# Zeroing a buffer in 47 pieces through a scan, four layer-norm columns made by ScalarE at its end, and one semaphore per shared weight

**Trace summary.** One profiled execution on the slowest core, in us unless ns is written; L12 is line 12 of the kernel. 1 busy time (PEld: TensorE's weight loads), 2 busy tenths in 40 slices (PEclk: granted clock), 3 DMA queues, 4 the chain that ended last, 5 costly groups with the idle time before them and its releaser, 6 DMA issues. The chain is left out here.

```text
span 1620.1 us, 21635 instructions
## 1 busy us (share of the span) xinstructions
PE 1466.9 (91%) x6308; PEld 640.0 (40%) x6309; DVE 1139.5 (70%) x1679; ACT 976.4 (60%) x1528; POOL 531.1 (33%) x342
## 2 busy tenths in 40 slices
PE   5678988889979899999999788899999999999899
PEld 2334434434434344444444343332333333244344
DVE  7989999999986222222223857789999999548975
ACT  3999999999933001111111542477878878868764
POOL 0679788688950710000003655605000000000000
PEclk7899989989989999999999899899999999999999
DMA  5202102002572565357524625354232332120344
GB/s 180 70 21 57 48 21 72 20 23 70 181 246 101 194 135 196 129 193 262 201 91 142 214 93 160 113 189 118 72 88 76 81 83 76 53 104 1 70 110 120
DMA packets 133478, 181.30 MB, mean 112 GB/s; under 512 B 46451, under 2 KB 80627, under 8 KB 132387
## 3 DMA queue, kind: packets, MB, share of 16 engines
q1 hardware_dynamic: 111878, 132.48, 27.7%
q0 software_dynamic: 6624, 23.14, 4.7%
q10 hardware_dynamic: 14912, 24.89, 4.6%
HBM read 109.29 MB, written 54.92 MB: 101 GB/s over the span
## 5 line engine op out<-in xcount | busy, mean ns | idle before, releaser
L265 POOL TENSOR_TENSOR m_hs<-m_hs,m_C 128x1024 f32<-128x1024 f32 x128 | 302.3, 2379 | 76.1 <-DVE m_hs L476 75.5
L1811 DVE TENSOR_REDUCE a_mx<-a_s 128x2 f32<-128x1024 f32 x256 | 303.2, 1218 | 33.1 <-PE a_s L1925 29.7
L476 DVE TENSOR_TENSOR_SCAN m_hs<-m_dA,m_d 128x512 f32<-128x512 f32 x256 | 293.7, 1200 | 9.4 <-PE m_d L622 8.5
L622 PE MATMUL m_d<-ident_sb,m_dBuT 128*128 128x128 f32 x1024 | 161.3, 289 | 30.8 <-DVE m_hs L476 23.2
L622 PEld LDWEIGHTS m_d<-ident_sb,m_dBuT 128*128 128x128 f32 x1024 | 115.7, 145 | 159.4 <-DVE m_hs L476 86.0
L371 ACT ACTIVATE m_dA<-m_dt,m_negA 128x512 f32<-128x512 f32 x256 | 168.1, 710 | 6.3 <-DVE m_hs L476 4.4
L1249 PE MATMUL e_gu<-e_w,e_xgT 128*128 x376 | 169.2, 592 | 0.0
L349 ACT ACTIVATE m_dBuT<-m_dtuT,m_BT 128x512 f32<-128x512 f32 x241 | 157.7, 710 | 0.1
L1925 PE MATMUL a_s<-ring_sb 96*128 96x512 bf16 x512 | 150.2, 383 | 4.5 <-DVE a_mx L1811 3.1
L917 ACT ACTIVATE e_sg<-e_gu 128x256 f32<-128x256 f32 x47 | 18.0, 384 | 224.6 <-PE e_gu L1249 224.6
L637 PE MATMUL m_y<-m_hs,m_fold 128*64 128x512 f32 x512 | 143.0, 639 | 0.4 <-POOL m_hs L265 0.4
(11 more groups left out here) (335 smaller groups left out, 2449.2 us busy)
## 6 DMA issues: line engine op xcount, KB each, us to landing
e_w<-in_ex_gu SPq DMA_DIRECT2D x16, 1024.0 KB, 6.2
ring_sb<-qk_dram SPq DMA_DIRECT2D x64, 192.0 KB, 3.1
xg_dram<-zeros_sb SPq DMA_DIRECT2D x2, 6016.0 KB, 28.3
e_xg<-xg_dram ACTq DMA_DIRECT2D x47, 256.0 KB, 2.7
yg_dram<-attn_sb ACTq DMA_DIRECT2D x47, 256.0 KB, 2.0
m_C<-c_dram SPq DMA_DIRECT2D x64, 128.0 KB, 2.9
m_dt<-m_dt SPq DMA_DIRECT2D x64, 128.0 KB, 2.3
e_w<-in_ex_dn SPq DMA_DIRECT2D x16, 512.0 KB, 7.5
```

Of the source, the lines that this page charges most:

```text
L265: pool.tensor_tensor(hs[:, J % RH], hs[:, J % RH], C2[:, N % RC].unsqueeze(1).broadcast_to([P, 2, L]), ALU.mult).then_inc(s_hc, 1)
L476: dve.tensor_tensor_scan(hs[:, J % RH, h], dA[:, j % RA], pd[j % RD][:], 0.0, ALU.mult, ALU.add)\
L622: last = pe.transpose(pd[j % RD][:, t * P:(t + 1) * P], dBuT[:, N % 2, t, g], ident[:])
L1811: dve.tensor_reduce(mx[:, r % 2, h * TB + 2 * c:h * TB + 2 * c + 2], psc[c][:], AX.X, ALU.max)\
```

**Timings so far.**

| what | value |
|---|---|
| time, median of 3 runs | 1608.97 us (1603.96 to 1612.16) |
| the profiled execution: time, span | 1621.97 us, 1620.1 us |
| TensorE matmul busy | 1466.9 us (91%) |
| VectorE, ScalarE, GpSimd busy | 1139.5 (70%), 976.4 (60%), 531.1 us (33%) |
| the two stores that zero xg_dram | 6016 KB each, first issued at 425.35 us |
| last instruction of the scan stage, first of the next | 469.08, 470.11 us |

**Reference program.**

```python
x = x + tanh(g_xattn[0]) * scan_part(ctx_1024, layernorm(x))       # state scan over 512 steps, 512 channels x 16 states
h = layernorm(x)                                                   # mean and variance over the last axis, eps 1e-5
scores = sigmoid(h @ gate_w); selected = top_k(scores + bias, 2)
shared = silu(h @ shared_gate_w) * (h @ shared_up_w) @ shared_down_w
routed = sum over the 2 selected experts of weight * (silu(g) * u @ down[e]), with g, u = split(h @ gate_up[e])
x = x + tanh(g_ffn[0]) * (shared + routed)
x = x + tanh(g_xattn[1]) * cross_attention(layernorm(x), ctx_1024)  # 32 heads
x = x + tanh(g_ffn[1]) * bitlinear_ffn(layernorm(x))                # 2048 hidden
```

**Modification.** Four things are changed. (1) The two stores that zero xg_dram at the end of the scan become 47 stores, one for each slot, of 128 x 512 elements each; SyncE issues one or two behind each load of C from the fifth on. (2) Behind ScalarE's last decay of the scan, ScalarE makes the mean, the sum of squared differences and the root for tiles 0 to 3 (the first sequence, whose tiles are final long before), with VectorE adding a reciprocal and a multiplication ahead of its last gate product; the MoE stage starts with ScalarE normalising these four tiles straight away, and VectorE's statistics for them go. (3) VectorE's copies of the first four turned tiles are interleaved with the statistics of tiles 6 and 7 and the variance and columns of the second group. (4) The three loads of the shared expert's weights count on a semaphore each, and each product waits only for its own.

```diff
                 for i in range(2):
                     sp.dma_start(C2[64 * i:64 * i + 64, N % RC],
                                  c_dram[p:p + 1, 2 * q + i, :].partition_broadcast(64)).then_inc(s_c[N % RC], 16)
+                if N == RC:
+                    sp.wait_ge(s_z0, 1)
+                for j in range(zeroed(N), zeroed(N + 1)):
+                    sp.dma_start(xg_dram[j].rearrange("p (c d) -> p c d", c=2),
+                                 zeros[:].unsqueeze(1).broadcast_to([P, 2, D // 2])).then_inc(s_zero, 16)
+
+            def zeroed(N):
+                return max(N - RC, 0) * ST // (B * PAIRS - RC)
...
-            sp.wait_ge(s_z0, 1)
-            for c in range(2):
-                sp.dma_start(xg_dram.rearrange("j p d -> p j d")[:, :, c * D // 2:(c + 1) * D // 2],
-                             zeros[:].unsqueeze(1).broadcast_to([P, ST, D // 2])).then_inc(s_zero, 16)
-
         @block.gpsimd
         def _(pool):
             pool.memset(zeros[:], 0.0).then_inc(s_z0, 1)
+            pool.memset(lead[:, 2], EPS).then_inc(s_eps, 1)
...
+            act.wait_ge(s_add, E4)
+            for t in range(TB):
+                if t >= 1:
+                    act.wait_ge(s_lead, t)
+                act.activation(junk[:], x_sb[:, t], ACT.Identity, accum_out=lead[:, 0, t:t + 1]).then_inc(s_lead, 1)
+            act.wait_ge(s_lead, TB)
+            act.activation(lead[:, 0], lead[:, 0], ACT.Copy, scale=-1.0 / D).then_inc(s_lead, 1)
+            for t in range(TB):
+                act.wait_ge(s_lead, TB + t + 1)
+                act.activation(junk[:], x_sb[:, t], ACT.Square, bias=lead[:, 0, t:t + 1], accum_out=lead[:, 1, t:t + 1])\
+                    .then_inc(s_lead, 1)
+            act.wait_ge(s_lead, 2 * TB + 1)
+            act.wait_ge(s_eps, 1)
+            act.activation(lead[:, 1], lead[:, 1], ACT.Sqrt, scale=1.0 / D, bias=lead[:, 2, 0:1]).then_inc(s_lead, 1)
...
+            dve.wait_ge(s_lead, 2 * TB + 2)
+            dve.reciprocal(lead[:, 1], lead[:, 1]).then_inc(s_lead, 1)
+            dve.wait_ge(s_lead, 2 * TB + 3)
+            dve.tensor_tensor(lead[:, 0], lead[:, 0], lead[:, 1], ALU.mult).then_inc(s_lead, 1)
             gate_sum(B - 1, E4 - 1)
             add(B - 1, E4 - 1)
...
-        s_ws = sem("shared_weights_loaded")
+        s_ws = [sem(f"shared_{n}_loaded") for n in ("gate", "up", "down")]
...
-            sp.dma_start(ws1[:, :, 0:F], a["sh_gate"].rearrange("(k p) e -> p k e", p=P)).then_inc(s_ws, 16)
-            sp.dma_start(ws1[:, :, F:2 * F], a["sh_up"].rearrange("(k p) e -> p k e", p=P)).then_inc(s_ws, 16)
+            sp.dma_start(ws1[:, :, 0:F], a["sh_gate"].rearrange("(k p) e -> p k e", p=P)).then_inc(s_ws[0], 16)
+            sp.dma_start(ws1[:, :, F:2 * F], a["sh_up"].rearrange("(k p) e -> p k e", p=P)).then_inc(s_ws[1], 16)
             sp.dma_start(lower[:], a["lower"]).then_inc(s_w, 16)
             sp.dma_start(bias[:], a["ex_bias"].partition_broadcast(P)).then_inc(s_w, 16)
             sp.dma_start(iota[:], a["iota"].partition_broadcast(P)).then_inc(s_w, 16)
-            sp.dma_start(ws2[:], a["sh_down"].rearrange("(k p) e -> p k e", p=P)).then_inc(s_ws, 16)
+            sp.dma_start(ws2[:], a["sh_down"].rearrange("(k p) e -> p k e", p=P)).then_inc(s_ws[2], 16)
...
-            pool.wait_ge(s_zero, 32)
+            pool.wait_ge(s_zero, 16 * ST)
...
-            root(0)
-            normalise(0)
+            for t in range(TB):
+                act.activation(xn[:, t], x_sb[:, t], ACT.Identity, scale=lead[:, 1, t:t + 1], bias=lead[:, 0, t:t + 1])\
+                    .then_inc(s_xn, 1)
             root(1)
...
-            statistics(0, 1, 2, 3)
-            variance(0)
-            columns(0)
             statistics(4, 5)
-            copy_x(0, 1, 2, 3)
-            statistics(6, 7)
+            copy_x(0)
+            statistics(6)
+            copy_x(1)
+            statistics(7)
+            copy_x(2)
             variance(1)
+            copy_x(3)
+            columns(1)
             statistics(8, 9)
-            columns(1)
             copy_x(4, 5)
...
             turn_x(0, 1, 2, 3)
             logits(0)
-            pe.wait_ge(s_ws, 16 * 3)
+            pe.wait_ge(s_ws[0], 16)
             shared_block(0, 0)
             turn_x(4, 5)
             turn_logits(0)
+            pe.wait_ge(s_ws[1], 16)
             shared_block(0, 1)
             turn_x(6, 7)
             logits(1)
...
+            pe.wait_ge(s_ws[2], 16)
             for n in range(4, NB):
```

More of the change, by code:

```diff
@@ L33, with mamba @@
 LN_READY = 2 * NT + 3
-def mamba(nc, x_sb, ident, identb, tg, a, c_dram, xg_dram, zeros, s_zero):
+def mamba(nc, x_sb, ident, identb, tg, a, c_dram, xg_dram, zeros, s_zero, lead):
     G8 = 2 * E4
@@ L60, in mamba @@
         w_xp = sb("w_xp", [P, E4, RX])
+        junk = sb("junk", [P, D])
         w_dt = sb("w_dt", [R, D])
@@ L101, in mamba @@
         s_cst = sem("c_stored")
+        s_eps = sem("epsilon_set")
+        s_lead = sem("first_layer_norm_steps")
         s_d2 = [sem(f"dt_doubled{i}") for i in range(E4)]
@@ L709, with moe @@
 GR = 8
-def moe(nc, x_sb, ident, tg, a, xg_dram, yg_dram, s_zero, early, s_early, attn, s_tab, slot, wk, tab_dram, yo, s_yst):
+def moe(nc, x_sb, lead, ident, tg, a, xg_dram, yg_dram, s_zero, early, s_early, attn, s_tab, slot, wk, tab_dram, yo, s_yst):
     with ExitStack() as ctx:
@@ L921, in root @@
             def root(c):
-                act.wait_ge(s_var, c + 1)
+                act.wait_ge(s_var, c)
                 act.activation(rstd[:, c * TB:(c + 1) * TB], rstd[:, c * TB:(c + 1) * TB], ACT.Sqrt).then_inc(s_sd, 1)
             def normalise(c):
-                act.wait_ge(s_nm, c + 1)
+                act.wait_ge(s_nm, c)
                 for t in range(c * TB, (c + 1) * TB):
@@ L1020, in columns @@
                 r = rstd[:, c * TB:(c + 1) * TB]
-                dve.wait_ge(s_sd, c + 1)
+                dve.wait_ge(s_sd, c)
                 dve.reciprocal(r, r).then_inc(s_ln, 1)
@@ L2531, in build @@
         s_zero = ctx.enter_context(nc.semaphore("slots_zeroed"))
-        mamba(nc, x_sb, ident, identb, tg, a, c_dram, xg_dram, zeros, s_zero)
+        lead = ctx.enter_context(nc.sbuf_tensor("lead_sb", [P, 3, TB], F32))
+        mamba(nc, x_sb, ident, identb, tg, a, c_dram, xg_dram, zeros, s_zero, lead)
         early = ctx.enter_context(nc.sbuf_tensor("early_sb", [P, KD * T], F32))
@@ L2536, in build @@
         yo = attn[:].rearrange("p i t c -> p (i t c)")[:, (NT - 2) * D:NT * D].rearrange("p (a d) -> p a d", a=2)
-        moe(nc, x_sb, ident, tg[:, 2:3], a, xg_dram, yg_dram, s_zero, early, s_early, attn, s_tab, slot, wk, tab_dram, yo, s_yst)
+        moe(nc, x_sb, lead, ident, tg[:, 2:3], a, xg_dram, yg_dram, s_zero, early, s_early, attn, s_tab, slot, wk, tab_dram, yo, s_yst)
         mark = ctx.enter_context(nc.semaphore("first_after_moe"))
```

**Predicted.** VectorE and ScalarE nearly saturated in the scan, then a serial chain from layer norm to routing with TensorE in program order. 1609.0 - 5.0 + 0.4 + 1.2, about 1605.5 us; range 1598 to 1612.

**Effect.** The kernel needs nearly the same time, 0.38% less.

The kernel takes 1601.32 us (median of 8 runs, 1597.03 to 1605.10) where the one before takes 1608.84 us (8 runs, 1603.66 to 1612.16): a ratio of 0.9962, with a 95% interval of 0.9946 to 0.9978, so 6.1 us less (3.5 to 8.7). The two medians are 7.5 us apart; what follows goes by the ratio, which has an interval.

What follows compares the result with a forecast made beforehand.

Steps and rivals of the forecast that it cites:

- this chain: Behind the scan, serial from layer norm over transposes and logits to routing; savings claimed to reach the end, 5.0 us together.
- The layer norm columns: At the MoE stage's start: first transpose about 3.7 us earlier, interleaving gives back about 1.2, first logits gain about 2.5.
- The wait for the weights and the clock: At the first shared product: 1.70 us wait goes, start about 4.2 us earlier; clock gives back up to 1.8, counted 0.8.
- VectorE's mixing: VectorE's statistics interleaved with copies after the first transposes: gives back about 1.2 us of the 3.7 gained.
- VectorE's two added operations: Reciprocal (0.18 us as a row) and multiplication before VectorE's last gate product in the scan: cost 0.4 us.
- The 47 pieces of the zeroing: In the scan, pieces ahead of dt doublings at sequence changes: cost up to 2.5 us, counted 1.2; zeroing itself gives nothing.
- The way to the other side: Pieces queue before doublings and C loads; ScalarE's stalls grow 0.6 to about 5 us per change: about 1618 us; slower 0.08.

**Why the prediction was right, and which terms were mis-sized.**

The forecast was a gain smaller than 0.5%, with the time at 1605.5 us and a range of 1598 to 1612. Measured were 1601.32 us against 1608.84, a ratio of 0.9962 (0.9946 to 0.9978). Direction and range hold; the gain is 6.1 us by the ratio where the terms forecast 3.4 (5.0 of gains, 1.6 of costs). The gains were sized too small and the costs too large, so both errors point the same way.

**The main cause.** TensorE works in program order, and its first product of the shared expert stood behind a semaphore that also counted the down weights, which land 8.8 to 9.7 us after their issue in five traces of six (6.8 in the other) and which no product needs before 520.56 us (the first down product after the change). Taking only that wait away from the old kernel, by a semaphore for each of the three loads, shortened the stage (the way from TensorE's last transposes of the scan to ScalarE's routing scores) from 44.1 us (mean of two executions) to 41.2, and the kernel to 0.9974 (0.9961 to 0.9987) of its time. Making the layer norm columns early gains 3.2 us more in the stage (37.98 us), but only with the wait gone: with the whole change made and the wait for all three weights put back, TensorE stood 6.18 us waiting, the stage took 46.46 us, and the kernel 1.0008 (0.9997 to 1.0019) of its time before. Without the semaphores the rest of the change is worth nothing that the runs can tell, as the weights arrive no earlier; the semaphores alone gain 2.9 of the 6.2 us in the stage and 4.2 of the 6.1 in the kernel's time. What the columns add to the semaphores is read from single traces: 3.2 us, and 3.7 us where the zeroing was put back as two stores, beside two executions of the kernel before that differ by 1.0 us. In the kernel's time the intervals with and without the columns overlap, so their share of it is not clear of noise. The order of VectorE's copies and statistics was never changed apart from the columns.

**Where the gain goes.** The prediction said that what this chain saves reaches the end, because the scatter and the first gather hang on the routing. The first half held: from the scores to the first gathered slot five traces out of six have 65.81 or 65.82 us, and 6.2 us less in the stage stand beside 6.1 us less in the kernel's time. The reason given is not the one that the traces show. TensorE waits 0.5 us for the routing's first product and then works without a pause up to the first slot, 10.46 us of shared expert products directly ahead of it, and the gather does not hold it. The gain is passed on by TensorE's own row of products, which starts earlier as a whole; a gather is waited for only at the third slot (0.78 to 1.93 us).

**The layer norm columns.** The forecast was: the first transposes 3.7 us earlier, 1.2 of it given back as VectorE mixes copies with statistics, so logits 2.5 us earlier. Measured from the scan's last turning: the transposes moved from 6.45 to 2.61 us, 3.8 earlier, and the logits from 11.17 to 7.97, 3.2 earlier. The step held, with 0.6 us given back and not 1.2; in the two other traces with the columns the logits start 7.52 us behind the last turning, with only 0.2 given back.

**The wait for the weights and the clock.** The forecast was: the first shared product 4.2 us earlier, and of 1.8 us lost to the lower clock 0.8 given back. Measured: 5.0 us earlier (13.94 to 8.97 us behind the last turning), and 1.7 us given back (5.40 to 3.70 us). These are the two mis-sized gains: 0.8 us in the start, most of it from the smaller price of VectorE's mixing, and 0.9 in the clock, where 0.8 was a guess between nothing and 1.8. The sum for the stage was 5.0 us forecast and is 6.7 between the two first profiles (6.2 against the mean of two executions of before).

The prediction took the product's slowness for an effect of the 5.8 us pause before the transposes alone. In the profile of before the clock had come back (0.87 from 478 to 482 us) and fell again (0.57) around the wait of 1.70 us for the weights. In a second execution of the same kernel there was no such wait, the clock stayed at 0.50 from the long pause on, and the product took 5.27 us. With the long pause left as it was and only the semaphores changed, the clock was at 0.98 from 478 to 482 us and the product took 3.70 us. So either idle time can leave the product at the lower clock, and these three traces do not tell how much of the 1.7 us each part of the change gives back. With the whole change and a wait of 6.18 us for all three weights, the clock was at 0.50 from 482 to 486 us and the product took 6.37 us. The Trainium skill describes this last case in "TensorE: Matmul & The Clock Gate", section "HAM oscillation — how this bites in real kernels": waits for DMAs between short bursts of products put the engine back to its half clock, so that the next burst starts slow. That trace agrees: 6.18 us of waiting were followed by a product of 6.37 us instead of 3.70.

**VectorE's two added operations.** The reciprocal and the multiplication ahead of the last gate product were charged 0.4 us. TensorE's wait before the last turning grew from 0.91 to 1.20 us, so 0.3: held.

**The 47 pieces of the zeroing.** The forecast was: up to 2.5 us longer waits of ScalarE for dt doubled over the partitions, of which 1.2 would count in the kernel's time. A piece took SyncE 0.60 us to issue, where 0.5 was estimated. ScalarE's waits grew by more, from 1.8 to 5.5 us (5.8 in the other trace with pieces, 2.0 to 2.6 in three other traces without), but VectorE waited 0.4 us for ScalarE's decays with the pieces and 0.4 with the two stores, so the longer waits did not reach it. With the two stores put back the kernel took 0.9964 (0.995 to 0.9978) of its time before, against 0.9962 with the pieces. So this is the step that failed among the costs: the 1.2 us charged are not seen; up to about 1 us is within the spread of the traces. That the zeroing had been hidden and would give nothing held as well.

**The way to the other side**, to about 1618 us, was a queue of pieces in front of the doubling, with stalls of ScalarE of about 5 us at each of three changes of sequence. The longest stall was 2.1 us, and VectorE's wait for decays did not grow by it.

A smaller count on the one shared semaphore would look like another way to a narrower wait. The Trainium skill says in "DMA: Bandwidth & Descriptors", section "Why a DMA increments its semaphore by 16 and not by 1", that when two DMAs in flight share a semaphore, early parts of the second can fill up the count that stands for the first before the first has wholly landed. No run here shows such a case, since no kernel waited for a part of the count of these loads.

**What to carry to other kernels.**

Before making the work ahead of a wait earlier, ask what the wait itself hangs on: work moved ahead of a transfer that lands at a fixed time only lengthens the wait (1.70 us before, 6.18 with the columns early), and on TensorE it may cost clock on top. Let an engine that works in program order wait, at each product, for the loads of that product alone; the semaphore for each load gave 4.2 of the 6.1 us by itself here, and without it the rest gave nothing that could be measured. An engine that then works without a pause passes the gain on by itself: look at what stands directly ahead of the next stage's first row before naming the chain that carries it. And before two profiles are compared, set each profiled execution's time beside the median of its kernel: 12.3 of the 24.9 us between the first two spans came from a pause in one execution.

**What the runs showed that was not expected.**

The same program, twice: in one execution TensorE's clock was at 0.50 from 474 to 478 us, came back (0.87 from 478 to 482) and fell again (0.57) around a wait of 1.70 us for weights; in the other it stayed at 0.50 from 470 to 482 us, with no such wait. The first shared product took 5.40 and 5.27 us, and the stage 44.65 and 43.63.

In one execution ScalarE and VectorE stood still behind the scatter's start with no releaser on the core, ScalarE for 27.63 us, and the first gathered slot came 12.3 us late. No other of the six traces has it; its cause was not found.

A load of 512 KB landed 6.8 to 9.7 us after its issue, in the same place of the same order of loads.
